# Blocks 0 and 1 of q, k and ffn streamed over two sets of four banks, with another order of loads at the start

## What was changed

- q, k and ffn of block 0 go to PS and PO, those of block 1 to the four PR banks, so both blocks are streamed piece by piece: four pieces with block 0 alone, then the two blocks in turn. Wv is still streamed for block 0 alone; block 2's q stands between its last four pieces.
- Tiles 0 to 3 of x are asked for at once, and the DMA of the small factors (`small`) moves from between Wq and Wk to behind Wk. The steps made from these factors (`lp`, `lu`, `t1`) stand together between the k and the ffn streams; `gd` of block 0 moves into the stream of Wv.
- Two tables of decays (128x1024 and 128x512, bf16) are no longer loaded: 24 columns come with COLS, and ScalarE spreads them (`lam`).
- The matmuls on the identity at the start go from 60 to 100, 10 and 18.

```diff
 def _consts():
...
-    lamkb = np.zeros((128, E))
-    for h in range(H):
-        lamkb[:, h * DH:(h + 1) * DH] = lamk[h][:, None]
     lamc = np.exp(-s * CH)
-    lamcb = np.zeros((128, NPAIR * DH))
+
+    lamcols = np.zeros((128, H + NPAIR))
+    lamcols[:, 0:H] = lamk.T
     for p in range(NPAIR):
-        lamcb[0:64, p * DH:(p + 1) * DH] = lamc[2 * p]
-        lamcb[64:128, p * DH:(p + 1) * DH] = lamc[2 * p + 1]
+        lamcols[0:64, H + p] = lamc[2 * p]
+        lamcols[64:128, H + p] = lamc[2 * p + 1]
...
+def both(w):
+
+    s = []
+    for k in range(4):
+        s += [("st", w, k, 1), ("st", w, k + 4, 0)]
+    return s + [("st", w, k, 1) for k in range(4, 8)]
+
+
 def make_steps():
 
-    s = [("ld", WQ, 0), ("ld", WQ, 1), ("xst", 0), ("ld", WQ, 2), ("xst", 1), ("xn", 0), ("xt", 0),
-         ("ld", WQ, 3), ("xn", 1), ("xt", 1)] + [("ld", WQ, k) for k in range(4, 8)]
-
-    s += [("st", WQ, 0, 0), ("st", WQ, 1, 0), ("xst", 2), ("xn", 2), ("small",), ("xst", 3), ("xn", 3)]
-    s += [("ld", w, k) for w in (WK, WF, WV) for k in range(8)]
-    s += [("st", WQ, 2, 0), ("xt", 2), ("st", WQ, 3, 0), ("xt", 3), ("st", WQ, 4, 0), ("st", WQ, 0, 1),
-          ("st", WQ, 1, 1), ("st", WQ, 5, 0), ("st", WQ, 2, 1), ("st", WQ, 6, 0), ("st", WQ, 3, 1),
-          ("st", WQ, 4, 1), ("st", WQ, 7, 0), ("st", WQ, 5, 1), ("st", WQ, 6, 1), ("st", WQ, 7, 1)]
-
-    s += [("st", WK, 0, 0), ("st", WK, 1, 0), ("lp",), ("st", WK, 2, 0), ("lu", 0), ("lu", 1),
-          ("st", WK, 3, 0), ("t1", 0), ("st", WK, 4, 0), ("t1", 1), ("st", WK, 5, 0), ("gd", 0, 0),
-          ("st", WK, 6, 0), ("gd", 0, 1), ("st", WK, 7, 0)]
-
-    for u in range(4):
-        s += [("K", 1, u), ("st", WF, 2 * u, 0), ("st", WF, 2 * u + 1, 0)]
-    s += [("xst", 4), ("xst", 5), ("xn", 4), ("xn", 5)]
-    for k, u in enumerate(four("F", 1) + four("Q", 2)):
-        s += [u, ("st", WV, k, 0)]
-        if k == 2:
-            s += [("xt", 4), ("xt", 5)]
+    s = [("ld", WQ, 0), ("ld", WQ, 1), ("ld", WQ, 2), ("xst", 0), ("xst", 1), ("xn", 0), ("xt", 0),
+         ("xn", 1), ("xt", 1), ("ld", WQ, 3), ("xst", 2), ("ld", WQ, 4), ("xst", 3), ("xn", 2), ("xn", 3)]
+    s += [("ld", w, k) for w in (WQ, WK) for k in range(8) if w != WQ or k >= 5] + [("small",)]
+
+    s += [("st", WQ, 0, 0), ("st", WQ, 1, 0), ("xt", 2), ("st", WQ, 2, 0), ("xt", 3), ("st", WQ, 3, 0)]
+    s += both(WQ) + [("lam",)]
+    s += [("st", WK, k, 0) for k in range(4)] + both(WK)
+    s += [("ld", WF, k) for k in range(8)] + [("ld", WV, k) for k in range(3)]
+    s += [("half",), ("lp",), ("lu", 0), ("lu", 1), ("t1", 0), ("t1", 1), ("xst", 4), ("xst", 5),
+          ("xn", 4), ("xn", 5)]
+    s += [("ld", WV, k) for k in range(3, 8)]
+    s += [("st", WF, k, 0) for k in range(4)] + both(WF)
+
+    for k in range(8):
+        s += [("st", WV, k, 0)]
+        if k in (1, 2):
+            s += [("xt", k + 3)]
+        if k in (3, 4):
+            s += [("gd", 0, k - 3)]
+        if k >= 4:
+            s += [("Q", 2, k - 4)]
     s += [("ld", WO, k) for k in range(6)] + [("qh", 0), ("kvd", 0), ("qh", 1), ("ld", WO, 6),
                                               ("ld", WO, 7)]
...
-    BANK = [PR[0][:], PR[1][:], PS[:, 0:512], PS[:, 512:1024],
-            PR[2][:], PR[3][:], PO[:, 0:512], PO[:, 512:1024]]
+
+    ABANK = [PS[:, 0:512], PS[:, 512:1024], PO[:, 0:512], PO[:, 512:1024]]
...
+    BEFORE, held = {}, [None] * 4
+    for st in STEPS:
+        if st[0] == "st" and st[2] == 0 and st[3] == 1:
+            for u in range(4):
+                v = ("st", "QKVF"[st[1]], 1, u)
+                BEFORE[v], held[u] = held[u], v
+        for u in [st + (0,), st + (1,)] if st[0] == "gd" else [st]:
+            if u in TURN:
+                BEFORE[u], held[TURN[u] % 4] = held[TURN[u] % 4], u
...
     def bank_free(u):
-        n = TURN[u]
-        if n >= 8:
-            return EMPTIED[TURNS[n - 4]]
-        return EMPTIED[("st", "Q", n % 4 // 2, n % 2)]
+        return EMPTIED[BEFORE[u]]
...
     def stream_bank(w, b, u):
-        return BANK[4 * b + u if w == WQ else (2, 3, 6, 7)[u]]
+        return PR[u][:] if b else ABANK[u]
...
     def sp_program(sp):
...
-                if e[1] in (3, 4, 6):
-                    sp.wait_ge(s_w[{3: (WQ, 0), 4: (WF, 4), 6: (WV, 7)}[e[1]]], 16)
+                if e[1] in (4, 6):
+                    sp.wait_ge(s_w[{4: (WF, 2), 6: (WV, 7)}[e[1]]], 16)
...
             if e == ("x", 5):
-                sp.wait_ge(s_w[(WV, 5)], 16)
-                for dst, src in ((LAMQB, dlamqb), (MASKT, dmaskt), (LAMKB, dlamkb), (LAMCB, dlamcb)):
+                sp.wait_ge(s_w[(WV, 4)], 16)
+                for dst, src in ((LAMQB, dlamqb), (MASKT, dmaskt)):
                     sp.dma_start(out=dst[:], in_=src).then_inc(s_m, 16)
...
     def dve_program(dve):
...
-            elif kind == "small":
+            elif kind == "half":
                 dve.wait_ge(s_cols, 16)
                 dve.tensor_scalar(out=HALF[:], in0=COLS[:, 8:24], scalar1=0.5, scalar2=None,
                                   op0=ALU.mult).then_inc(s_half, 1)
...
     def act_program(act):
...
+            elif kind == "lam":
+                act.wait_ge(s_cols, 16)
+                for out, col, n in ((LAMKB, 24, 16), (LAMCB, 40, 8)):
+                    act.activation(out=A(out, 0, 0, [[64, n], [1, 64]]),
+                                   in_=A(COLS, 0, col, [[1, n], [0, 64]]),
+                                   func=AF.Copy).then_inc(s_lam, 1)
...
     def pe_program(pe):
...
             if kind == "xt":
                 t = st[1]
-                if t == 0:
-
-                    pe.wait_ge(s_id, 16)
-                    for i in range(60):
+                if t <= 1:
+
+                    if t == 0:
+                        pe.wait_ge(s_id, 16)
+                    for i in range((100, 10)[t]):
                         pe.matmul(PO[:, 512:640], IDB[:], IDB[:], start=True, stop=True)
...
                 if k == 0 and w == WQ:
+                    if b == 0:
+                        for i in range(18):
+                            pe.matmul(PO[:, 512:640], IDB[:], IDB[:], start=True, stop=True)
                     pe.wait_ge(s_xte, 2 * b + 2)
                 for u in range(4):
-                    if k == 0 and w == WK:
-                        pe.wait_ge(*EMPTIED[("st", "Q", u // 2, 2 + u % 2)])
+                    if k == 0 and b == 1:
+                        pe.wait_ge(*bank_free(("st", "QKVF"[w], b, u)))
                     elif k == 0 and w != WQ:
-                        pe.wait_ge(*EMPTIED[("st", "K" if w == WF else "F", 0, u)])
+                        pe.wait_ge(*EMPTIED[("st", {WK: "Q", WF: "K", WV: "F"}[w], 0, u)])
                     if k == 0 and w == WF and u % 2 == 0:
...
```

More of the change, by code:

```diff
@@ L65, in _consts @@
     lamk = np.exp(-s[:, None] * (CH - 1.0 - j)[None, :])
-    lamkb = np.zeros((128, E))
-    for h in range(H):
-        lamkb[:, h * DH:(h + 1) * DH] = lamk[h][:, None]
     lamc = np.exp(-s * CH)
-    lamcb = np.zeros((128, NPAIR * DH))
+    lamcols = np.zeros((128, H + NPAIR))
+    lamcols[:, 0:H] = lamk.T
     for p in range(NPAIR):
-        lamcb[0:64, p * DH:(p + 1) * DH] = lamc[2 * p]
-        lamcb[64:128, p * DH:(p + 1) * DH] = lamc[2 * p + 1]
+        lamcols[0:64, H + p] = lamc[2 * p]
+        lamcols[64:128, H + p] = lamc[2 * p + 1]
     return dict(
-        maskt=maskt.astype(BF), lamqb=lamqb.astype(BF), lamkb=lamkb.astype(BF),
-        lamcb=lamcb.astype(BF), identb=np.eye(128, dtype=BF))
+        maskt=maskt.astype(BF), lamqb=lamqb.astype(BF),
+        lamcols=lamcols.astype(BF).astype(np.float32), identb=np.eye(128, dtype=BF))
 def block_steps(b, fill):
@@ L184, in build @@
     dwg2 = nc.dram_tensor("wg2", [128, 512], F32, kind="ExternalInput").ap()
-    dcol = nc.dram_tensor("cols", [128, 24], F32, kind="ExternalInput").ap()
+    dcol = nc.dram_tensor("cols", [128, 48], F32, kind="ExternalInput").ap()
     dldown = nc.dram_tensor("ldownt", [100, 4], F32, kind="ExternalInput").ap()
@@ L191, in build @@
     dlamqb = nc.dram_tensor("lamqb", [128, 1024], BF16, kind="ExternalInput").ap()
-    dlamkb = nc.dram_tensor("lamkb", [128, 1024], BF16, kind="ExternalInput").ap()
-    dlamcb = nc.dram_tensor("lamcb", [128, 512], BF16, kind="ExternalInput").ap()
     didb = nc.dram_tensor("identb", [128, 128], BF16, kind="ExternalInput").ap()
@@ L238, in build @@
     U4 = mk("U4", [128, 1024], BF16)
-    COLS = mk("COLS", [128, 24], F32)
+    COLS = mk("COLS", [128, 48], F32)
     HALF = mk("HALF", [128, 16], F32)
@@ L275, in build @@
     s_half = sem("halves_ready")
+    s_lam = sem("decays_spread")
     s_bst = sem("bn_stats_done")
@@ L479, in dve_program @@
                 if g == 0 and w == 0:
-                    dve.wait_ge(s_m, 4 * 16)
+                    dve.wait_ge(s_m, 2 * 16)
                 dve.wait_ge(s_s, 2 * g + w + 1)
@@ L489, in dve_program @@
                 dve.wait_ge(s_kt, g + 1)
+                if g == 0:
+                    dve.wait_ge(s_lam, 1)
```

(13 more changed lines are left out.)

## The program it belongs to

```python
xn = layernorm(x)                                   # per core: 2048 x 1024
q, k, v = silu(xn @ Wq), silu(xn @ Wk), silu(xn @ Wv)
o  = lightning_attn(split(q), split(k), split(v), s)  # 16 heads of 64, chunks of 128 rows:
#   o  = (q k^T * mask) v + lam_q * (q kv)
#   kv = lam_c * kv + (k * lam_k)^T v
gate = sigmoid(xn @ Wg1 @ Wg2)
a = (layernorm(o) * gamma + beta) * gate @ Wo
W2 = up_aux @ (lora_up @ (lora_down @ down_aux))
g = silu(xn @ W.T + b + xn @ W2.T)                   # the ffn
y = x + a * g
```

## Baseline

| | before |
|---|---|
| median of three runs | 395.44 us (394.01 to 416.96) |
| profiled execution's own time | 393.11 us |
| its span on the slowest core | 391.5 us |
| TensorE busy | 369.9 us (94%) |
| ScalarE, VectorE, GpSimd busy | 188.8, 162.2, 148.3 us |
| chain that ended last | TensorE 83%, DMA 5%, issue 4%, VectorE 3% |

### Profiler output for the unedited kernel

One profiled execution on the slowest core, in us unless ns is written; L12 is line 12 of the kernel. 1 busy time (PEld: TensorE's weight loads), 2 busy tenths in 40 slices (PEclk: granted clock), 3 DMA queues, 4 the chain that ended last, 5 costly groups with the idle time before them and its releaser, 6 DMA issues.

```text
span 391.5 us, 10571 instructions; the slowest of 8 cores (386.6 to 391.5 us)
## 1 busy us (share of the span) xinstructions
PE 369.9 (94%) x4014; PEld 286.5 (73%) x4014; DVE 162.2 (41%) x226; ACT 188.8 (48%) x381; POOL 148.3 (38%) x197
## 2 busy tenths in 40 slices
PE   5659999999999899999999999999999999998995
PEld 5448778774766788786788857886688578857885
DVE  2420003104458747770546334480535234725534
ACT  1222553523674565537535474436546642474470
POOL 3951332406274462743042800725033605251412
PEclk9568999999999999999999999999999999999999
DMA  7999999999000640450305012150305200200113
GB/s 165 172 147 165 164 157 219 157 253 296 17 2 2 180 148 2 160 160 5 110 3 197 21 28 84 59 160 1 109 3 161 55 2 15 97 2 2 54 57 109
DMA packets 17217, 38.13 MB, mean 97 GB/s; under 512 B 3322, under 2 KB 5626, under 8 KB 17168
## 3 DMA queue, kind: packets, MB, share of 16 engines
q1 hardware_dynamic: 9600, 26.39, 21.3%
q0 software_dynamic: 7568, 11.06, 19.1%
HBM read 40.12 MB, written 8.39 MB: 124 GB/s over the span
## 4 chain that ended last, share of the span: by engine, by line
PE 83%; DMA 5%; issue 4%; DVE 3%; POOL 2%; ACT 1%; DVEq 0%; POOLq 0%; SPq 0%; ACTq 0%
PE pr L778 45%; PE pr L789 11%; PE pr L648 5%; PE po L711 3%; PE ps L819 3%; DMA COLS<-cols 2%; PE po L847 2%; PE ps L711 2%; DMA WQ<-wq 2%; PE pr L738 2%; PE pr L711 2%; PE pr L861 1%; PE pr L802 1%; PE po L835 1%; POOL RING L946 1%
## 5 line engine op out<-in xcount | busy, mean ns | idle before, releaser
L910 POOL TENSOR_SCALAR VEO<-MVO 128x1 f32<-128x1 f32 x16 | 4.4, 277 | 150.4 <-DVE MVO L445 150.4
L484 DVE TENSOR_TENSOR SAB<-ps,MASKT 128x1024 bf16<-128x1024 f32 x32 | 39.2, 1224 | 49.0 <-PE ps L819 49.0
L637 ACT ACTIVATE UN<-pr,HALF 128x128 bf16<-128x128 bf16 x128 | 46.3, 470 | 16.5 <-PE pr L648 16.5
L778 PE MATMUL pr<-XNT,WK 128*128 128x256 bf16 x448 | 52.6, 273 | 0.0
L778 PE MATMUL pr<-YT,WO 128*128 128x256 bf16 x448 | 51.9, 273 | 0.6 <-DVE SG L523 0.6
L778 PE MATMUL pr<-XNT,WF 128*128 128x256 bf16 x448 | 52.3, 273 | 0.0
L789 PE MATMUL pr<-WV,XNT 128*128 128x512 bf16 x224 | 51.2, 379 | 0.0
L778 PEld LDWEIGHTS pr<-XNT,WF 128*128 128x128 bf16 x448 | 42.4, 98 | 7.7 <-issue 3.0
L778 PEld LDWEIGHTS pr<-YT,WO 128*128 128x128 bf16 x448 | 42.9, 98 | 6.8 <-issue 1.9
L778 PEld LDWEIGHTS pr<-XNT,WK 128*128 128x128 bf16 x448 | 42.7, 98 | 5.4
L778 PE MATMUL pr<-XNT,WQ 128*128 128x256 bf16 x384 | 45.8, 273 | 0.0
(11 more groups left out here) (106 smaller groups left out, 498.1 us busy)
## 6 DMA issues: line engine op xcount, KB each, us to landing
RING<-x SPq DMA_DIRECT2D x16, 512.0 KB, 7.1
RING<-xt SPq DMA_DIRECT2D x16, 512.0 KB, 4.7
y<-RING SPq DMA_DIRECT2D x14, 512.0 KB, 3.8
WQ<-wq POOLq DMA_DIRECT2D x8, 256.0 KB, 9.3
WK<-wk POOLq DMA_DIRECT2D x8, 256.0 KB, 11.5
WF<-wt POOLq DMA_DIRECT2D x8, 256.0 KB, 9.2
WV<-wv POOLq DMA_DIRECT2D x8, 256.0 KB, 11.9
WO<-wo POOLq DMA_DIRECT2D x8, 256.0 KB, 9.9
```

The lines of the kernel that those rows point to most:

```text
L484: dve.tensor_tensor(out=SAB[:, w * 1024:(w + 1) * 1024], in0=PS[:], in1=MASKT[:, w * 1024:(w + 1) * 1024], op=ALU.mult).then_inc(s_mk, 1)
L637: ins = act.activation(out=UN[:, f * 128:(f + 1) * 128], in_=bank16(st)[:, f * 128:(f + 1) * 128], func=AF.Identity, bias=HALF[:, 8 + f:9 ...
L778: mm = pe.matmul(bank(st)[:, j * 256:(j + 1) * 256], WS[w][:, k * 1024 + oc * 128:k * 1024 + (oc + 1) * 128], src[:, k * 256:(k + 1) * 256 ...
```

## Timing with the edit

New time over old: 0.9953, so close to no change.

| | before | after |
|---|---|---|
| median | 394.54 us (7 runs, 394.01 to 432.73) | 392.54 us (7 runs, 391.42 to 393.10) |
| ratio to the kernel before | 1 | 0.9953, 95% interval 0.9935 to 0.9972 |
| profiled execution's own time | 393.11 us | 392.62 us |
| its span on the slowest core | 391.5 us | 391.0 us |
| spans of the eight cores | 386.6 to 391.5 us | 383.7 to 391.0 us |

Some executions, two of the seven before among them (416.96 and 432.73 us), fall into a slower state of the chip; medians count them, ratios and all comparisons of cores leave them out.

A forecast was written before the change was run, and what follows sets the result against it. TensorE was taken to bound the kernel, with the gain before 30 us: 9.5 - 1.5 - 2.5 + 1.5 is 7 us off 395.44, or 388.0 us, range 383.0 to 393.5.

The forecast's parts named there:

- The q stream: Before 30 us: with tile 3 asked for at the start and the clock held up, up to 9.5 us go, less 1.5.
- 1.5 for doubts: Taken off the 9.5 us: the clock may fall again before the first pieces, and Wq may come late for block 1.
- The part for the clock: From 10 to 30 us: more matmuls on the identity hold the clock up; within the 9.5 us, not sized alone.
- The weights keep ahead: Behind the q stream: Wf's last piece had landed by 59.47 us, before TensorE used it at 65.4; no cost taken.
- the constants should not be late: At the scores: their constants were expected in time; no cost taken.
- The knot of the low-rank steps lp, lu and t1: All four PR banks end together, ScalarE needs about 0.6 us each, TensorE has nothing else: costs about 2.5 us.
- Small waits won back: Between whole and streamed steps, and from loads no longer queued behind the factors: about 1.5 us comes back.
- The way to a slower time: Two blocks drain pieces faster than they land, and the low clock stays through q: 397 us; slower by over 2%, 0.03.

## Looking back

### Why the prediction missed

The direction was right and the size was not: 388.0 us were forecast (383.0 to 393.5) and 392.54 measured, 2 us of a forecast 7. (The 7 were taken off 395.44, the median of three runs; seven runs put the kernel before at 394.54.)

**Main cause.** TensorE was made early, and the loads were asked for late. GpSimd asks for the weights and works on the layer norms of x in one order, and the change put requests behind layer norms that have to wait for x: the last three pieces of Wq behind tiles 2 and 3, the last five of Wv behind tiles 4 and 5, and the mask of the scores behind the landing of Wv's fifth piece. On the slowest core TensorE began the stream of k at 33.71 us, 6.06 earlier than before, and gave back 4.55 of that by the first scores. It waited 0.81 us for Wf and 2.36 for Wv, whose pieces were asked for at 69.12 us only, and the low clock behind that wait cost about 1.6 us; the mask landed at 89.9 us. With Wv asked for before those tiles and the mask when Wf had landed, the kernel took 390.26 us, ratio 0.9864 (0.9823 to 0.9905) against 0.9953 (0.9935 to 0.9972) for the change as made. That shows half or more of the missing 4.5 us to be the order of these loads: 2.3 us by the medians, 3.5 by the ratios (0.0089 of 394.5).

That order decided how far the slowest core fell behind, not how fast the cores were on average: the gap in a pair of cores fell from 4.75 to 2.25 us (2.35 before the change), and the mean span of the eight cores stayed at 387.0 and 386.9 us. What keeps the mean there was not isolated. In that better kernel the slowest core began k 5.85 us earlier than before instead of 8, and needed 52.91 us from there to the first scores, 2.4 more than before where the forecast allowed 1; it still waited 1.9 us for a small factor, 1.0 for Wv and 0.9 for Wq. Memory bandwidth as a whole is a rival that no run excludes, and no run asked for Wq's last pieces ahead of the layer norms.

Asking for tile 3 of x at once, with nothing else of the change (its layer norm before the small factors), took the kernel to 391.58 us, ratio 0.9930 (0.9906 to 0.9954), as much as the whole change. There the next limit showed: k began 4.1 to 5.6 us earlier on seven of the eight cores, and then the masked scores waited 0.6 to 2.35 us for tables that landed no earlier than before. In the kernel before, these tables let GpSimd go on at 87.94 us on the slowest core, and TensorE reached the first scores at 90.28, so a forecast of 7 us needed them to land earlier too. In the changed kernel they did so on the early cores (GpSimd went on at 80.3 to 84.0 us) and not on the late ones (88.2 to 90.0).

**The q stream (9.5 for an early tile 3 and a clock held up, less 1.5 for doubts: 8 us).** The mechanism was right as to tile 3, the size was 6.06 us on the slowest core. The part for the clock was worth nothing: with the matmuls on the identity as before the clock fell to 0.66 between 10 and 20 us, k began at 31.7 to 33.9 us all the same, and the time was 392.49 us. The loads of x and Wq end the q stream, not TensorE's rate.

**"The weights keep ahead" and "the constants should not be late".** This step failed. It was read from the trace before, where GpSimd asked for Wv's sixth piece at 59.47 us. The diff itself puts five of those requests behind two layer norms in GpSimd's order; that was in plain sight and not costed. On the slowest core Wf cost 0.81 us, Wv 2.36 us, and the low clock behind it about 1.6 us (the two pieces of Wv and two `gd` from 75.10 to 79.09 us took 4.0 us; at the full clock two pieces of 0.87 and two `gd` of 0.33 are 2.4). Together that is 4.8 us, which accounts for the 4.55 given back.

**The knot of the low-rank steps lp, lu and t1 (a cost of 2.5 us).** It was there, somewhat smaller: 0.62 + 0.58 + 0.63 = 1.8 us of waits for ScalarE.

**Small waits won back (1.5 us).** They were: the kernel before waited 0.72, 0.22 and 0.95 us, 1.9 in all, for ScalarE between the start of k and the first scores, and these waits are gone. So the knot and this term cancel where a net cost of 1 us was forecast: an early core, which waited for no load, needed 50.50 us from the start of k to the first scores, and the kernel before 50.51 us.

**The way to a slower time (397 us).** It was half right in kind: late pieces did cost, but because they were asked for late; that two blocks drain a piece faster than it lands was not shown. When the small factors were put back ahead of Wk in the kernel with the better order of loads, TensorE waited 1.2 to 4.9 us for Wk and the time went from 390.26 to 393.97 us. There too the request was late: on one of the late cores GpSimd spent 4.7 us asking for the factors first, and TensorE then waited 4.76 us for Wk.

**What was not thought of.** The cores of a pair do not end together, and the metric is the slowest core. In the changed kernel one of each pair came 4.4 to 5.7 us before the other in the profiled execution. The kernel before had such gaps too (2.35 us in the middle of 34 executions, up to 8.1), so a mean gain of 3.6 us over the cores became one of 2.5 us on the slowest.

### What to carry to other kernels

Before adding up what an earlier start wins, look for the next thing that ends last: as long as a load lands when it did, its slack against its first use caps the gain (2.3 us for the tables here, with 7 forecast; an early tile 3 alone won 2.7 us by the medians). A load's request waits in the order of the engine that issues it, so read the diff for what each request now stands behind, and don't take landing times from the old trace. With several cores, look at the mean and the spread over them apart: here a better order of requests moved the slowest core by 2 us and the mean by none.

### What the runs showed of the hardware

Two cores of a pair can load at different rates for a while, and here a pause between requests made most of the difference. These are the windows from 20 to 30 us of cores 4 and 5 after (busy time by engine, clock, DMA share, GB/s):

```profile
20.00:30.00 10.00, 8.69 (x79) 7.04 (x79) 0.35 (x2) 1.45 (x3) 3.81 (x8) 1.00 0.93 119
20.00:30.00 10.00, 9.17 (x83) 7.64 (x81) 0.00 (x0) 2.47 (x5) 3.26 (x7) 1.00 1.05 166
```

119 and 166 GB/s; the other pairs had 108 and 175, 134 and 172, 120 and 177. It looks like an uneven share, but from 20 to 22 us core 4 moved 24 GB/s, its DMA engines busy 0.54, and core 5 moved 137; GpSimd had asked for Wq's last three pieces at 19.15 us on core 4 and at 17.81 on core 5, each behind tile 3 of x. Why tile 3 reaches one core of a pair later than the other was not tried. From 24 to 30 us, with both at work, the pairs are closer (147 and 164 GB/s on these two, 149 and 172, 165 and 153, 152 and 173 on the others), 311 to 325 GB/s in sum; before it was 304 to 314. The Trainium skill says in "HBM Reference", section "Specifications (TRN2)", that the two cores of a memory domain share its bandwidth; the sums do not contradict it, but no run had one core of a pair load alone, so it isn't shown here.

Asking for a load takes GpSimd's time whatever the load's size: 0.54 us for a piece of a small factor of 0.4 KB, 0.53 us for a piece of a weight that lands as 256 KB. Asking for eight pieces of small factors ahead of Wk kept GpSimd 4.7 us, and TensorE then waited 4.76 us for Wk.

The clock was worth nothing in a stretch that loads end: 0.66 against 1.00 from 10 to 20 us made no difference to the time (392.49 and 392.54 us); the slower matmuls only used up waits.
